# Two-level GAT and attention block: the row of GAT 2's lower branch spread through DRAM, and new orders of work

**Profiler page.** How to read it: one execution, slowest core, us unless ns; L and a number is a source line. 1 busy time by engine, 2 the same in 40 slices (tenths; PEclk the granted TensorE clock), 3 DMA queues, 4 the chain that set the end, 5 groups by cost and what they waited for, 6 DMA issues and landing times.

```text
span 813.8 us, 13403 instructions
## 1 busy us (share of the span) xinstructions
PE 743.8 (91%) x4227; PEld 445.6 (55%) x4227; DVE 669.1 (82%) x1572; ACT 664.1 (82%) x1155; POOL 462.4 (57%) x646
## 2 busy tenths in 40 slices
PE   4768799999999999999999999999999999979841
PEld 2537574656575655657565756556565656433220
DVE  3646488897998989898989989898989899988841
ACT  2335478797989999898989899998989898998962
POOL 9323524273655656483846556564838465766564
PEclk9979899999999999999999999999999999998985
DMA  6000303030302103030303021030203030112000
GB/s 248 13 10 12 97 14 92 2 104 1 86 21 66 54 27 91 26 93 1 117 2 96 23 65 55 27 92 27 79 1 105 1 94 26 52 40 80 14 13 26
DMA packets 36630, 42.53 MB, mean 52 GB/s; under 512 B 4160, under 2 KB 29888, under 8 KB 36288
## 3 DMA queue, kind: packets, MB, share of 16 engines
q1 hardware_dynamic: 35696, 40.39, 17.0%
q10 hardware_dynamic: 848, 1.11, 0.4%
HBM read 12.13 MB, written 4.19 MB: 20 GB/s over the span
## 4 chain that ended last, share of the span: by engine, by line
PE 79%; DVE 9%; ACT 4%; POOL 3%; issue 3%; DMA 1%; SPq 0%; ACTq 0%; POOLq 0%; DVEq 0%
PE oacc L1469 13%; PE sc L1448 13%; PE side L1325 12%; PE side L1254 10%; PE side L1380 7%; PE side L1302 6%; PE side L1343 3%; PE side L1292 3%; PE side L1404 3%; DVE probs L1113 2%; PE side L1412 2%; PE side L1356 2%; PE side L1492 2%; PE side L1500 1%; PE sc L1446 1%
## 5 line engine op out<-in xcount | busy, mean ns | idle before, releaser
L1113 DVE TENSOR_TENSOR probs<-sc,neg_heads 128x1024 f32<-128x1024 f32 x224 | 269.3, 1216 | 34.2 <-PE sc L1448 31.6
L750 ACT ACTIVATE probs<-probs 128x1024 f32<-128x1024 f32 x224 | 231.3, 1074 | 1.5 <-DVE probs L1113 1.5
L1448 PE MATMUL sc<-Qs,Ks 99*128 99x512 bf16 x512 | 157.0, 383 | 5.5 <-DVE probs L1113 4.5
L1469 PE MATMUL oacc<-probs,v 128*32 128x512 f32 x1024 | 136.3, 606 | 0.9 <-ACT probs L750 0.9
L1325 PE MATMUL side<-h,att 128*128 128x257 f32 x512 | 116.7, 380 | 1.8 <-DVE att L944 1.1
L497 POOL TENSOR_SCALAR var<-mv 128x4 f32<-128x4 f32 x64 | 15.1, 236 | 168.7 <-DVE mv L1089 167.6
L1325 PEld LDWEIGHTS side<-h,att 128*128 128x128 f32 x512 | 95.6, 190 | 17.3 <-issue 1.2
L1448 PEld LDWEIGHTS sc<-Qs,Ks 99*128 99x128 bf16 x512 | 44.4, 98 | 92.2 <-issue 55.0
L487 POOL TENSOR_TENSOR low<-low,neg_T 128x1024 f32<-128x1024 f32 x32 | 67.7, 2139 | 11.7 <-DVE low L983 11.7
L1302 PE MATMUL side<-Wfc,out 128*128 128x258 f32 x256 | 67.9, 401 | 1.8 <-ACT out L619 0.9
L784 ACT ACTIVATE y1n<-attn,offset,rstd 128x128 f32<-128x128 f32 x128 | 55.6, 491 | 13.8 <-POOL offset L508 13.8
(11 more groups left out here) (152 smaller groups left out, 1478.1 us busy)
## 6 DMA issues: line engine op xcount, KB each, us to landing
Qs<-att SPq DMA_DIRECT2D x96, 128.0 KB, 2.4
Ks<-att SPq DMA_DIRECT2D x96, 128.0 KB, 2.4
xT<-in_x_cols_dram SPq DMA_DIRECT2D x16, 256.0 KB, 2.6
x_nat<-in_x_dram SPq DMA_DIRECT2D x16, 256.0 KB, 2.8
out_dram<-y1n SPq DMA_DIRECT2D x16, 256.0 KB, 3.0
probs<-in_adj_rows_dram SPq DMA_DIRECT2D x1, 1024.0 KB, 9.1
probs<-in_adj_cols_dram SPq DMA_DIRECT2D x1, 1024.0 KB, 11.1
probs<-in_attention_rows_dram ACTq DMA_DIRECT2D x1, 384.0 KB, 5.4
```

What stands on the lines that cost most here:

```text
L750: nc.scalar.activation(probs[:, unit % 2, s, :, :], src, ACT.Exp, scale=SCALE).then_inc(S["probs_ready"][p], 1)
L1113: nc.vector.tensor_tensor(probs[:, unit % 2, s, :, :], sc[k % 2][:, :, :], neg_heads[:, 2 * jp:2 * jp + 2, :], ALU.add).then_inc(S["masked ...
L1448: last = nc.tensor.matmul(sc[k % 2][:, i, :], Ks[p][:, g * GH + s, j * P:(j + 1) * P], Qs[p][:, g * GH + s, :], start=(k in DVE_MASKED), s ...
L1469: last = nc.tensor.matmul(oacc[s * STRIP:(s + 1) * STRIP, :], v[p][:, 2 * jp + i, g, s, :], probs[:, unit % 2, s, i, :], start=(jp == 0 an ...
```

**Timings so far.**

- time, median of 3 runs: 814.31 us (813.58 to 815.22)
- profiled execution: time / span: 815.59 us / 813.8 us
- TensorE matmul (PE) busy: 743.8 us, 91% of the span
- VectorE (DVE) busy: 669.1 us, 82%
- ScalarE (ACT) busy: 664.1 us, 82%
- GpSimd (POOL) busy: 462.4 us, 57%
- chain that ended last: PE 79%, DVE 9%, ACT 4%, POOL 3%, issue 3%

**Computes.**

```python
def _gat(inp, adj_mask, W, a):
    h = jnp.matmul(inp, W)
    F_ = h.shape[-1]
    f1 = jnp.matmul(h, a[:F_, 0])
    f2 = jnp.matmul(h, a[F_:, 0])
    e = jax.nn.leaky_relu(f1[:, :, None] + f2[:, None, :], ALPHA)      # ALPHA = 0.2
    if adj_mask is not None:
        e = jnp.where(adj_mask[None, :, :] > 0, e, NEG_INF)
    att = jax.nn.softmax(e, axis=2)
    return jax.nn.elu(jnp.einsum('bij,bjf->bif', att, h))

def _L0_gnn_ref(x, adj, ...):
    out = jax.nn.relu(jnp.matmul(x, mlp1_w) + mlp1_b)                  # 128 -> 256
    out = jax.nn.elu(_gat(jax.nn.relu(out), None, W_fc, a_fc)) + out   # GAT 1, 256 wide
    out = jax.nn.relu(jnp.matmul(out, mlp2_w) + mlp2_b)                # 256 -> 128
    out = jax.nn.elu(_gat(jax.nn.relu(out), adj, W_hand, a_hand)) + out  # GAT 2, 128 wide, masked
    return jax.nn.relu(out)

def _L1_gnn_ref(x, adj, ...):           # N = 512, C = 128, 8 heads of 16
    q, k, v = jnp.split(jnp.einsum('fnc,ck->fnk', x, w_qkv), 3, axis=-1)
    scores = jnp.einsum('fnhd,fmhd->fhnm', q, k) / jnp.sqrt(D)
    scores = jnp.where((adj > 0)[None, None, :, :], scores, -1000000000.0)
    attn = jax.nn.softmax(scores, axis=-1)
    t = jnp.einsum('fhnm,fmhd->fnhd', attn, v).reshape(F, N, C)
    x = _layernorm(x + t, ln1_g, ln1_b)
    h = jax.nn.relu(jnp.einsum('fnc,cd->fnd', x, w1) + b1)
    return _layernorm(x + jnp.einsum('fnd,dc->fnc', h, w2) + b2, ln2_g, ln2_b)

x = _layernorm(x + _L0_gnn_ref(x, adj, ...), axis=-1)
x = _layernorm(x + _L1_gnn_ref(x, adj, ...), axis=-1)
```

**Patch.** Each node's term for the lower branch is stored to DRAM as it lies (partition p, tile t), and read back as one row of 512 that is broadcast to all 128 partitions, into a free quarter of `att`. `low_branch2` reads that row from SBUF with its two indices exchanged, where it read a PSUM bank before. TensorE's four transposes for `R2_rows` go, `R1_rows` keeps its own, and `arguments2` waits for `rows2_made` itself. The orders of the steps on all engines and the banks of the side uses are other ones; part of the steps moved over the edge of the round, which shifts no data. Of the order lists of ScalarE and TensorE parts are left out here.

```diff
--- before.py
+++ after.py
@@ -34,13 +34,14 @@
 ACT_NORMS = (0, 1, 2, 3)
 
 SIDE = {
-    "out1_0": 0, "out1_1": 0, "h1_0": 0, "h1_1": 2, "h1_2": 1, "h1_3": 0, "f1_rows": 1, "R_rows": 2,
-    "gat1_0": 1, "gat1_1": 0, "gat1_2": 2, "gat1_3": 1, "gat1T_0": 2, "gat1T_1": 1, "out2": 2, "h2_0": 2,
-    "h2_1": 0, "f2_rows": 1, "R1_rows": 2, "R2_rows": 1, "gat2_0": 1, "gat2_1": 0, "out2T": 2, "x1T": 0,
-    "q": 0, "k": 2, "v": 0, "oT_0": 0, "oT_1": 0, "y1T": 0, "hid": 1, "ff": 1,
+    "out1_0": 0, "out1_1": 1, "h1_0": 1, "h1_1": 0, "h1_2": 1, "h1_3": 2, "f1_rows": 1, "R_rows": 0,
+    "gat1_0": 0, "gat1_1": 2, "gat1_2": 1, "gat1_3": 0, "gat1T_0": 2, "gat1T_1": 1, "out2": 2, "h2_0": 1,
+    "h2_1": 2, "f2_rows": 1, "R1_rows": 0, "gat2_0": 1, "gat2_1": 2, "out2T": 1, "x1T": 0, "q": 2, "k": 0,
+    "v": 1, "oT_0": 2, "oT_1": 0, "y1T": 2, "hid": 2, "ff": 2,
 }
 
-INTERLEAVED = ("x_loaded", "xT_loaded", "stacked", "stored", "shift_stored", "shift_loaded")
+INTERLEAVED = ("x_loaded", "xT_loaded", "row2_stored", "row2_spread_ready", "stacked", "stored", "shift_stored",
+               "shift_loaded")
 
 
 def masked_so_far(k):
@@ -61,6 +62,7 @@
     x_dram = x.rearrange("b (p t) c -> b p t c", t=T)
     out_dram = out.rearrange("b (p t) c -> b p t c", t=T)
     shift_dram = nc.dram_tensor("shift_dram", (2, 3, HEADS, T, P), BF16).ap()
+    row2_dram = nc.dram_tensor("row2_dram", (2, P, T), F32).ap()
 
     with ExitStack() as ctx:
         def sb(name, shape, dt=F32):
@@ -133,6 +135,7 @@
         x1T = out2
         x1T_q = [sb("x1T_q", [P, N])] * 2
         qk_parts = [att[p][:, 0:3, :].bitcast(BF16).rearrange("p s (i n) -> p i s n", i=2) for p in range(2)]
+        row2_spread = [att[p][:, 3, :] for p in range(2)]
         qk_rest = low
         in_range = sb("in_range", [P, 1], I32)
         row_max = pair("row_max", [P, HEADS, T])
@@ -193,7 +196,7 @@
         names = """x_loaded xT_loaded out1_made out1_ready h1_made h1_copied local1_ready f1b_made fmax1_ready
         arg1_ready fac1_ready clamp1_ready rows1_made att1_ready gat1_made rz1_ready neg1_ready
         pos1_ready u1_ready w1_ready gat1_ready gat1T_made res1_ready out2_made out2_ready h2_made h2_copied
-        f2b_made fmax2_ready s2_ready row2_ready rows2_made low2_ready arg2_ready argm0_ready argm1_ready f2s_ready
+        f2b_made fmax2_ready s2_ready row2_ready rows2_made row2_stored row2_spread_ready low2_ready arg2_ready argm0_ready argm1_ready f2s_ready
         att2_ready gat2_made rz2_ready neg2_ready pos2_ready u2_ready w2_ready sum2_ready
         out2T_made sum2b_ready y0_ready x1_ready x1T_made x1T_copied query_ready q_made k_made v_made high_ready rest_ready
         mid_ready low_ready stacked v_copied
@@ -337,6 +340,20 @@
                 stack_terms(a, 2)
 
             @live
+            def spread_out(a):
+                p = a[1]
+                sp.wait_ge(S["row2_ready"][p], count("row2_ready", a, 2))
+                sp.dma_start(row2_dram[p], row2[p][:, 1, :]).then_inc(S["row2_stored"][p], 16)
+
+            @live
+            def spread_in(a):
+                p = a[1]
+                sp.wait_ge(S["gat1_made"][p], count("gat1_made", a, T))
+                sp.wait_ge(S["row2_stored"][p], count("row2_stored", a, 16))
+                sp.dma_start(row2_spread[p], row2_dram[p:p + 1].rearrange("o p t -> o (p t)").broadcast_to((P, N))
+                             ).then_inc(S["row2_spread_ready"][p], 16)
+
+            @live
             def store_out(b):
                 rows_out = batch_of(out_dram, b)
                 sp.wait_ge(S["o_ready"][b[1]], count("o_ready", b, 2))
@@ -376,13 +393,15 @@
 
             def one_round(a, b, c, d, e, f, g):
                 stack_high(d)
+                spread_out(c)
+                spread_in(c)
                 stack_mid(d)
+                load_range(d)
                 stack_low(d)
-                load_range(d)
                 shift_queries(d)
-                load_xT(later(a, 2))
+                load_xT(later(a, 1))
+                store_out(g)
                 load_x(later(a, 0))
-                store_out(g)
 
             rounds(one_round)
             for p in range(2):
@@ -575,27 +594,27 @@
                                         ).then_inc(S["y2g_ready"][p], 1)
 
             def one_round(a, b, c, d, e, f, g):
-                affine2(g)
-                inverse_deviation(f, 1)
+                column_masks(b)
+                residual3(g)
                 row_terms2(c)
-                residual3(g)
                 low_part(d, 0)
                 low_part(d, 1)
-                column_masks(b)
+                keep_x1(e)
                 affine1(f, 0)
                 affine1(f, 1)
                 mask_arguments2(c, 0)
                 mask_arguments2(c, 1)
-                keep_x1(e)
                 inverse_deviation(g, 3)
+                add_bias2(f)
                 inverse_deviation(f, 2)
-                add_bias2(f)
                 inverse_deviation(c, 0)
                 finish_gat1(b, 0)
                 finish_gat1(b, 1)
+                residual1(e)
                 head_masks(c)
-                residual1(e)
                 query_cols(c)
+                affine2(f)
+                inverse_deviation(e, 1)
 
             rounds(one_round)
 
@@ -678,8 +697,9 @@
             @live
             def low_branch2(a, j):
                 p = a[1]
-                act.wait_ge(S["rows2_made"][p], count("rows2_made", a, 2))
-                nc.scalar.activation(low[p][:, j, :], side("R2_rows", a)[:, :], ACT.Identity,
+                act.wait_ge(S["row2_spread_ready"][p], count("row2_spread_ready", a, 16))
+                nc.scalar.activation(low[p][:, j, :].rearrange("q (t p) -> q t p", t=T),
+                                     row2_spread[p].rearrange("q (p t) -> q t p", t=T), ACT.Identity,
                                      bias=f2s[p][:, j:j + 1]).then_inc(S["low2_ready"][p], 1)
 
             @live
@@ -801,67 +821,67 @@
                                      ).then_inc(S["hid_ready"][p], 1)
 
             def one_round(a, b, c, d, e, f, g):
-                factors1(b)
-                high_part(d, 0)
                 high_part(d, 1)
-                exp_scores(e, 6)
                 exp_scores(e, 7)
                 normalise(f, 1, 0)
-                copy_v(d)
...
                 elu_twice1(b, 1, 0)
                 elu_twice1(b, 1, 1)
-                normalise(f, 2, 0)
+                take_group(e, 1)
                 copy_h1(a, 1)
-                take_group(e, 1)
-                exp_scores(d, 1)
-                copy_h1(a, 2)
-                copy_h1(a, 3)
+                exp_scores(d, 2)
                 normalise(c, 0, 0)
-                exp_scores(d, 2)
+                exp_scores(d, 3)
+                keep_occupied(b)
                 normalise(c, 0, 1)
-                exp_scores(d, 3)
+                exp_scores(d, 4)
                 relu_out2(b)
                 copy_x1T(c)
-                keep_occupied(b)
                 normalise(f, 2, 1)
                 copy_h2(b, 0)
                 copy_h2(b, 1)
-                exp_scores(d, 4)
                 exp_scores(d, 5)
+                exp_scores(d, 6)
+                high_part(c, 0)
 
             rounds(one_round)
 
@@ -979,6 +999,7 @@
             @live
             def arguments2(a, j):
                 p = a[1]
+                dve.wait_ge(S["rows2_made"][p], count("rows2_made", a))
                 dve.wait_ge(S["low2_ready"][p], count("low2_ready", a, T, j + 1))
                 nc.vector.scalar_tensor_tensor(low[p][:, j, :], side("R1_rows", a)[:, :],
                                                h2[p][:, j, 1:2], low[p][:, j, :], ALU.add, ALU.max
@@ -1175,64 +1196,64 @@
                                               ).then_inc(S["shift_step"][p], 1)
 
             def one_round(a, b, c, d, e, f, g):
-                neighbour_max(c, 1)
+                rest(d, 1)
+                mask_scores(e, 8)
+                middle_part(d, 0)
+                middle_part(d, 1)
+                mask_scores(e, 9)
+                local_max1(b)
                 bound_scores(d, 3)
-                prepare_hand(a)
-                rest(d, 0)
-                rest(d, 1)
-                clamp1(b)
-                middle_part(d, 0)
-                mask_scores(e, 8)
-                bound_scores(c, 0)
-                mask_scores(e, 9)
-                middle_part(d, 1)
                 mask_scores(e, 10)
                 mask_scores(e, 11)
+                statistics(g, 3)
+                bound_scores(d, 4)
+                arguments1(b)
+                mask_scores(e, 12)
                 arguments2(c, 0)
                 arguments2(c, 1)
+                load_range(d)
+                bound_scores(c, 0)
                 arguments2(c, 2)
                 arguments2(c, 3)
-                mask_scores(e, 12)
                 mask_scores(e, 13)
-                bound_scores(d, 4)
+                row_maxima(d)
```

(206 more changed lines are left out.)

22 lines of the change are left out of this document (9 added, 13 removed).

**Outcome.** Run time went up by 8.2%.

The changed kernel took 881.38 us (median of 4 runs, 876.53 to 884.79), beside 813.94 us for the kernel before on the same chip (median of 4 runs). The ratio is 1.0816, with a 95% interval of 1.079 to 1.0843: 8.2% slower, where 806.8 us was forecast.

What follows compares the result with a forecast made beforehand. TensorE was taken to bound the kernel where the change acts (busy 89.89 of 90 us). 814.3 - 6.5 (transposes) - 1 (fill and drain) = 806.8 us, with the row's delay hidden; range 799 to 814 us.

Steps and rivals of the forecast that it cites:

- The late row: Lower-branch row through DRAM: store 2.4 us plus load 2.6 us, so some 5 us after GpSimd's operations instead of about 0.5 us.
- The orders: New step orders: both neighbour maxima moved into the round before, scores started two units sooner, expected to hide the row's 5 us.
- ScalarE's reads: ScalarE's reads of the row in the lower branch: expected about as quick from SBUF as from PSUM.
- The orders' own worth: Fill and drain: could move either way with the new orders; 1 us of gain was given.
- The transposes: TensorE, four of eight row transposes fewer per batch: 0.44 us a batch, 7.0 us over 16, taken as 6.5 us.
- strongest way to the other side: Row or reordered work late, TensorE waiting 1 us in each of 16 rounds: 823.8 us; chance of slower 0.14.

**Why the prediction was wrong.**

**The main cause.** The kernel became 67.4 us slower since the row reached ScalarE late and was slow to read there, and ScalarE's list is in order, so steps of other batches waited behind it and TensorE behind them. With the changed kernel's orders kept, a plain read in place of the strided one gave 28.4 us back (881.4 to 853.0 us), a constant tile in the row's place, ready at once and read with the same stride, gave 32.3 us back (849.1 us), and the constant tile with a plain read 58.3 us (823.1 us). That is 86% of the loss. TensorE's largest wait went with them: for `relu_hid`, the feed-forward step of an older batch that ScalarE's new list has behind the third of its four reads, TensorE waited 34.0 us in the changed kernel, 17.5 us with the plain read, 18.2 us with the constant tile and 2.0 us with both.

**The late row: the step mis-sized and wrongly judged to be hidden.** The forecast put the row some 5 us behind GpSimd's terms, 2.4 us for the store and 2.6 us for the load, and had the new orders hide it. It was 7.2 us in the median, and 7.6 us in the round that was read: 1.6 us until the store's turn behind six stacking transfers, which SyncE issued in its order, 2.3 us for a store of 2 KB, 3.7 us for the load of 256 KB. The forecast had taken no place in the queue (0.8 us or more in 15 of the 16 batches), and the load, with a median of 3.9 us, took 1.3 us more than the load of `xT` that it was sized by. The Trainium skill, "DMA: Bandwidth & Descriptors", section "Anatomy of one DMA — SWDGE (gpsimd) path", puts the fixed cost of a transfer that GpSimd issues at about 2.0 us whatever its size. The store here was issued by SyncE, and with a median of 1.9 us for 2 KB it came near that figure. A round trip through DRAM pays for two landings, since the kernel starts the load only when the store has landed.

**The orders: right that they hide, wrong that they hide all.** With the old orders and the row change alone the kernel took 936.7 us, with the new ones 881.4 us, 55 us less. The row's way and its reads cost 124.9 us in the old orders (936.7 against 811.8 us with a constant tile in the row's place) and 58.3 us in the new ones, so the new orders hid about half of it. What they did not hide: ScalarE still idled 25.8 us in front of its first read, and TensorE waited 34.0 us for `relu_hid` behind the reads.

**ScalarE's reads: the step that failed outright.** They were expected to be about as quick from SBUF as from PSUM. From PSUM they took 688 ns. From SBUF, with 16 bytes from one element to the next, they took 1206 ns, and 1217 ns from a tile that no transfer touches; from SBUF without the stride 707 ns. So SBUF was nearly as quick as expected, and the exchanged indices cost 499 ns a read, 2.0 us a round, 32 us in all. A plain read in their place gave 28.4 us back with the row late, and 26.0 us with the constant tile in its place. The Trainium skill, "Advanced Engine Details and Errata", section "Memory Cachelines", says that SBUF has lines of 16 bytes, and that an access to another line each time is penalised. The stride here is one such line, and the three durations agree with it.

**The orders' own worth: 1 us of gain was taken, 11.3 us of loss measured.** The forecast gave the new orders nothing in a full round and 1 us of gain in fill and drain. With a constant tile in the row's place, read as it lies and ready at once, the new orders gave 823.1 us and the old ones 811.8 us. A full round took 44.9 us with the new ones and 44.7 us with the old ones; 9.9 us of the difference were there before the fourth batch reached the second attention. TensorE waited 27.3 us for VectorE's `clamp1`, a step of GAT 1 on four numbers of each partition, with the new ones and 2.5 us with the old ones. VectorE's new list has that step behind the work on the row, where it runs beside GpSimd's mask addition and takes 1.90 us in place of 0.16 us. In the first 190 us, where most of the loss arose, these waits were 11.9 us against 2.5 us. That they are the cause is not shown: no run moved the step, and a full round has such a wait too and is only 0.2 us longer.

**The transposes: half the size, and hardly any of it in the full rounds.** 6.5 us were forecast for four transposes fewer in each of 16 batches. In the old orders, with the row replaced by a constant tile, it was 3.5 us (interval of the ratio 0.9941 to 0.9974, so 2.1 to 4.8 us). The forecast had 0.44 us come back in each full round, and less in the fill. A full round became 0.1 us shorter, and the fourth batch's second attention started 3.2 us earlier. Most of the difference is in the chain of a full round: two later matmuls went from 0.86 us to 1.12 us, as they now waited for a PSUM bank whose reader the transposes had covered. TensorE's 89.89 busy of 90 us had been read as if all of it were matmul time on the path; without the four transposes it was busy for 89.88 us of the same stretch.

**The sum as measured**, each term from a difference of medians: 815.25 us before (in these runs), - 3.5 for the transposes, + 11.3 for the new orders and banks, + 58.3 for the row's way and its reads, 881.4 us. It adds up because each run differs from the next by one term; in another order of the steps the terms would be others, as the 124.9 us above show. The forecast's strongest way to the other side was that the row or the reordered work comes late and TensorE waits 1 us a round, 823.8 us. The way was the right one and its size was not: a full round became 3.5 us longer, and the fill up to the third batch's second attention 26.9 us. How the queue, the two landings and TensorE's clock share the 30 to 32 us of the late row was not tried one by one.

**What to carry to other kernels.**

A value that goes through DRAM costs two landings and its place in the issuing queue, so it pays only where the chain behind it has that much slack; here four transposes, 0.44 us of TensorE's chain, were traded for a row that came 7 us after its terms to an engine whose list also feeds TensorE. If data must be reordered, look which side pays: an exchanged index on an operand that is read four times is paid four times. And before time is booked as saved on an engine that looks full, look what stands right behind the removed work and which wait it covered.

**What the runs showed of the hardware.**

ScalarE's activation over 128 x 512 fp32 took 688 ns from PSUM, 707 to 712 ns from SBUF, and 1206 to 1217 ns from SBUF with 16 bytes from one element to the next.

VectorE's `clamp1` over 128 x 4 fp32, from SBUF to SBUF, took 0.16 us where no long GpSimd operation ran. Where GpSimd's addition over 128 x 1024 fp32 ran at the same time, it ended within 0.03 us of that addition: after 1.90 us with the new orders and a constant tile read as it lies, after 1.19 us in the changed kernel, where it started later within the addition.

TensorE's wait for `relu_hid` cost more than its own length. In the changed kernel (stretch, its length, busy time of PE, PEld, DVE, ACT and POOL, granted clock, DMA share, GB/s):

```profile
398.00:399.60 1.60, 0.00 (x0) 0.00 (x0) 1.27 (x2) 1.60 (x3) 0.80 (x1) 1.00 0.30 95
399.70:401.70 2.00, 2.00 (x12) 1.77 (x16) 1.06 (x3) 2.00 (x6) 1.36 (x2) 0.50 0.00 0
401.70:404.20 2.50, 2.50 (x18) 0.51 (x17) 2.50 (x3) 2.50 (x4) 2.34 (x3) 0.74 0.01 3
404.20:407.00 2.80, 2.80 (x20) 1.97 (x17) 2.80 (x5) 2.19 (x4) 2.57 (x4) 1.00 0.03 6
```

After 3.08 us in which TensorE idled, the granted clock stood at 0.50, its level of 1.2 GHz, and came back to 1.00 by 404.2 us. The eight matmuls of `feed_out` took 2.05 us there, and 1.05 us in the run with the constant tile and the plain read, where the wait in front of them is gone:

```profile
409.25 1.05 PE L1518 MATMUL side<-M,y1T 128*128 128x128 f32 x8
```

Over the whole execution the mean granted clock was 0.925 to 0.935 in the four runs of the changed kernel and 0.964 to 0.970 in the four of that run.
